# A fourth column block of the first layer's folds between the operand loads and the first scores

**Trace summary.** One profiled execution on the slowest core, in us unless ns is written; L12 is line 12 of the kernel. 1 busy time (PEld: TensorE's weight loads), 2 busy tenths in 40 slices (PEclk: granted clock), 3 DMA queues, 4 the chain that ended last, 5 costly groups with the idle time before them and its releaser, 6 DMA issues. The chain is left out here.

```text
span 2774.7 us, 42251 instructions
## 1 busy us (share of the span) xinstructions
PE 2339.2 (84%) x15634; PEld 1383.1 (50%) x15634; DVE 1931.3 (70%) x4990; ACT 1410.1 (51%) x2817; POOL 669.1 (24%) x844
## 2 busy tenths in 40 slices
PE   7897889878899777897889877888888897989887
PEld 4443445535455343453555534645455554656555
DVE  2755766797477978569766686787567774688587
ACT  4365444435534433343565666656565656656531
POOL 0010012000021011210034313354334533344222
PEclk9799999989999887998989878999999998999899
DMA  6545132212412123220302212121122212111000
GB/s 181 125 112 126 49 76 59 42 28 57 116 29 58 34 50 69 75 43 25 75 15 53 65 27 66 25 51 38 43 36 53 54 34 53 26 36 29 9 1 16
DMA packets 102673, 149.64 MB, mean 54 GB/s; under 512 B 11963, under 2 KB 90147, under 8 KB 95843
## 3 DMA queue, kind: packets, MB, share of 16 engines
q1 hardware_dynamic: 102466, 146.94, 22.7%
HBM read 97.88 MB, written 49.02 MB: 53 GB/s over the span
## 5 line engine op out<-in xcount | busy, mean ns | idle before, releaser
L1995 ACT ACTIVATE prob<-bank 128x512 f32<-128x512 f32 x576 | 323.8, 602 | 314.4 <-PE bank L1051 158.5
L2033 ACT ACTIVATE prob<-prob 128x512 f32<-128x512 f32 x576 | 341.4, 629 | 81.6 <-DVE prob L1572 80.6
L1518 DVE CUSTOM_DVE_ANT_0 bank<-bank,mask_qk 128x128 f32<-128x128 f32 (+3 forms) x512 | 245.3, 504 | 87.3 <-PE bank L1034 86.3
L2265 POOL TENSOR_TENSOR prob<-prob,Y 128x256 f32<-128x256 f32 (+1 forms) x320 | 205.0, 652 | 330.8 <-ACT prob L2033 324.0
L1034 PE MATMUL bank<-SK,SQ 102*128 102x512 bf16 (+3 forms) x768 | 215.6, 355 | 61.3 <-issue 16.5
L1051 PE MATMUL bank<-SQ,SK 105*128 105x512 bf16 (+3 forms) x768 | 229.0, 345 | 22.5 <-DVE row_max L1518 9.4
L1572 DVE TENSOR_SCALAR prob<-bank 128x512 int32<-128x512 int32 x288 | 194.1, 681 | 72.1 <-PE bank L1121 72.0
L1246 PE MATMUL bank<-arena 128*128 128x385 f32 (+2 forms) x576 | 228.4, 523 | 18.2 <-DMA arena<-A_dram 13.5
L1275 PE MATMUL bank<-arena 128*128 128x256 f32 (+2 forms) x880 | 232.8, 390 | 0.7 <-DVE row_max L1518 0.5
L1331 PE MATMUL bank<-arena 128*128 128x352 f32 x512 | 192.2, 509 | 25.8 <-ACT arena L1930 25.3
L1121 PE MATMUL bank<-SQ,SK 96*128 96x512 bf16 (+3 forms) x768 | 193.4, 342 | 10.3 <-ACT prob L2028 4.9
(11 more groups left out here) (229 smaller groups left out, 4591.4 us busy)
## 6 DMA issues: line engine op xcount, KB each, us to landing
qk_dram<-qk_parts SPq DMA_DIRECT2D x128, 192.0 KB, 2.8
SQ<-qk_dram SPq DMA_DIRECT2D x32, 384.0 KB
SK<-qk_dram SPq DMA_DIRECT2D x32, 384.0 KB
SQ<-qk_dram SPq DMA_DIRECT2D x32, 256.0 KB
SK<-qk_dram SPq DMA_DIRECT2D x32, 256.0 KB
A_dram<-arena SPq DMA_DIRECT2D x48, 154.0 KB
VO_dram<-arena SPq DMA_DIRECT2D x48, 154.0 KB
arena<-A_dram SPq DMA_DIRECT2D x4, 1232.0 KB, 11.7
```

Of the source, the lines that this page charges most:

```text
L1518: masked = e.tensor_tensor_reduce(bank[:, 0:width], bank[:, 0:width], mask_qk[:, HALF - width:HALF], 1.0, NEG, ALU.add, ALU.max, to)
L1995: e.activation(prob[number % NPROB][:, :], bank[:, :], ACT.Exp).then_inc(scalar_emptied, 1)
L2033: e.activation(pr, pr, ACT.Square, bias=EPS_POW / 2, scale=0.5).then_inc(squared, 1)
L2265: e.tensor_tensor(mine, mine, factors, ALU.mult).then_inc(diag_decayed, 1)
```

**Starting point.**

| | before |
|---|---|
| time, median of 3 runs | 2781.82 us (2776.0 to 2783.64) |
| profiled execution | 2776.05 us, span 2774.7 us |
| PE busy over the span | 2339.2 us (84%) |
| DVE busy | 1931.3 us (70%) |
| ACT busy | 1410.1 us (51%) |
| POOL busy | 669.1 us (24%) |
| PE busy, 65 to 78 us | 0.01 of 13.00 us, granted clock 0.58, DMA share 0.96 |
| PE busy, 78 to 107 us | 25.24 of 29.00 us, granted clock 0.62, DMA share 0.73 |
| DVE busy, 78 to 107 us | 24.76 of 29.00 us |
| PE busy, 107 to 150 us | 42.56 of 43.00 us, granted clock 0.99, DMA share 0.22 |

**Reference program.**

```python
x = x + _L0_attn_ref(_layernorm(x), w_attn, w_proj)        # 16 heads of 16, causal, ALiBi
x = x + _L0_xattn_ref(_layernorm(x), ctx_768, Wq, Wk, Wv, Wo, bo)
x = x + _L0_ffn_ref(_layernorm(x), w_gate, w_up, w_down)   # ternary weights
...                                                        # the second layer

def _L0_xattn_ref(x, context, Wq, Wk, Wv, Wo, bo):         # 16 heads of 64
    q, k, v = heads(x @ Wq), heads(context @ Wk), heads(context @ Wv)
    scores = jnp.einsum('bhid,bhjd->bhij', q, k) * scale
    attn = jax.nn.softmax(scores, axis=-1)
    out = jnp.einsum('bhij,bhjd->bhid', attn, v)
    return out.transpose(0, 2, 1, 3).reshape(...) @ Wo + bo
```

**Change tried.** Block 3 of the first layer's folds leaves the stream that is merged with the first batch's attention, and stands as a whole in the list after the loads of the first two groups. The cost of the merged stream goes down by one block. (In the kernel before, `fold_steps(0, 3, 3)` is empty.)

```diff
     phases = [(chained(opening_steps(), first_layer_steps(0)), opening + round0,
-               chained(fold_steps(0, 3), ternary_steps()), weights0 - 3 * FOLD)]
+               chained(fold_steps(0, 4), ternary_steps()), weights0 - 4 * FOLD)]
...
     order += [("load", 0), ("load", 1)]
-    ... + [step for step, _ in fold_steps(0, 3, 3)]
+    ... + [step for step, _ in fold_steps(0, 3, 4)]
```

More of the change, by code:

```diff
@@ L506, in schedule @@
     order = [step for step, _ in statistics_steps("a", 0, 0, 0, NT, 0)] + [step for step, _ in merged((front_steps(0, 0), FRONT0, 0.0, 1.0), (fold_steps(0, 0, 3), 3 * FOLD, 0.0, 1.0))]
-    order += [("load", 0), ("load", 1)] + [step for step, _ in fold_steps(0, 3, 3)]
+    order += [("load", 0), ("load", 1)] + [step for step, _ in fold_steps(0, 3, 4)]
     for attention, cost_a, other, cost_b in phases:
```

**After the run.** Change in run time: +0.8%.

The changed kernel takes 2801.09 us (median of 6 runs, 2798.1 to 2805.03), the kernel before 2779.48 us beside it (median of 6, 2773.29 to 2783.75). The ratio is 1.008, with a 95% interval of 1.0064 to 1.0095: slower by 22.2 us (1.008 - 1 of 2779.48; 17.8 to 26.4 by the interval; the two medians lie 21.6 us apart). The profiled execution took 2805.03 us, its span is 2803.7 us.

What follows compares the result with a forecast made beforehand. No engine is full where the change acts; ScalarE's wait for queued stores holds TensorE. The first score comes 26 us later, about 5 us come back: net 21 us slower, 2803 us, range 2791 to 2811.

Steps and rivals of the forecast that it cites:

- TensorE stops near 71 us, at block 4's first `fold_A`: Before the first scores, block 4's fold_A waits for a fold_kv copy behind the fold_V copies; TensorE stops near 71 us.
- The stores land at about 97.88 us, whatever the block's place: Block 3's fold_A stores queue behind operand loads and three 1 MB loads of x; ScalarE resumes at 97.88 us.
- First score near 104.3, 26 us later: From 97.88: ScalarE copies 2.4, 0.6, 0.85, then TensorE fold_A 0.7, values 1.89; first score near 104.3, not 78.13.
- All that follows shifts with it: The maxima behind the first score, and everything after, shift with its 26 us delay.
- About 5 us come back from the work moved out of a full stretch: Fold work moved to the gap leaves a stretch where TensorE is 99% busy; about 5 us come back.
- Each `fold_V` copy reuses the buffer of a `fold_A` of its block: On ScalarE, each fold_V copy needs the store of a fold_A of its block landed, because it reuses that buffer.
- The way named for the other side: Stores land before the loads of x finish, ScalarE free by 78 us: 5 us faster, 2777 us; over 0.3% faster: 0.05.

Runs made afterwards that it cites:

- a run as fast as the kernel before: Kernel before with block 3's four fold_A put behind the operand loads, its fold_V left in place: 2774.17 us against 2776.4, ratio 1.0001.

**Why the prediction was right, and which of its steps were not.**

A block of the folds is two `fold_kv`, then four `fold_A` and four `fold_V`. Each step is a product on TensorE and a copy on ScalarE; those of `fold_A` and `fold_V` also end in a store to DRAM. The change put block 3 behind the loads of the first scores' operands, which SyncE issues together with three 1 MB loads of x.

The main cause of the loss (2801.09 us against 2779.48; 22.2 us by the ratio) is one wait. Block 3's `fold_V` copies, now early in ScalarE's order, waited 33.67 us for `fold_A` stores that stood behind the operand loads and the loads of x. The copy of block 4's `fold_kv` stood behind them, TensorE waited 30.39 us for that, and the first score started at 104.93 us instead of 78.13. With the order of work on TensorE, VectorE and ScalarE kept and only the queue ahead of the stores shortened (second operand load and loads of x behind the block), the wait was 11.81 us and the kernel took 2778.06 us, a ratio of 1.0009 (0.9996 to 1.0021) to the kernel before. With the block's `fold_A` in the gap and its `fold_V` left where they were, it took 2774.17 us, a ratio of 1.0001.

- *TensorE stops near 71 us, at block 4's first `fold_A`.* Right: it stopped at 69.94, at that step.
- *The stores land at about 97.88 us, whatever the block's place.* Right: the first landed at 96.82. The copies were made by 63.15, far earlier, but the queue was the same.
- *First score near 104.3, 26 us later.* Right: 104.93, 26.8 later, with the terms 2.22 for four `fold_V` copies, 0.59 for the values and 0.86 for a `fold_kv` copy. That it came within 0.6 us is in part luck, as slips of opposite sign cancelled. `fold_A` took 1.39 us and the values 3.62 where 0.7 and 1.89 were put: between 78 and 107 us the granted clock was 0.51 of full speed, the lower level of 1.2 GHz. Against that, ScalarE was free 1.1 us earlier than reckoned.
- *All that follows shifts with it.* Right: the maxima of the first group of heads end 27.4 us later and those of the ninth group, near 640 us, 24.6 later. Behind that the two traces drift apart, to 32.5 us at the sixteenth group and 29.0 at the end; a run as fast as the kernel before was also 10.5 us late at its sixteenth group.
- *About 5 us come back from the work moved out of a full stretch.* Not settled. From the 27.4 us at the first group to the measured 22.2 (17.8 to 26.4) it would be 5.2, with room for 1.0 to 9.6. But the two traces, of one execution each, show only 2.8 us come back by the ninth group, and nothing at the end of the span. The gap filled without the wait was worth nothing that could be measured: two more `fold_A` in it gave a ratio of 1.0001 (0.9987 to 1.0016).
- *Each `fold_V` copy reuses the buffer of a `fold_A` of its block.* Wrong. The two have buffers of their own and share only the semaphores that count the stores. The forecast came out because that shared count makes the copy wait for the `fold_A` store all the same. With the copy waiting for its own buffer's last store alone, it ran at 66.95 us, and the scores began at 78.25. Even so the loss did not go: the copy of block 4's first `fold_A` held ScalarE for 25.87 us, until 100.07, for block 3's stores, TensorE stopped after five scores, and the kernel still took 2795.79 us against 2778.69, a ratio of 1.0069 (1.0046 to 1.0092). At least 13.8 us of that wait are for a buffer in use; the store that ended it was one that the buffer did not need.

The way named for the other side, stores that land before the loads of x are through, did not happen in this kernel. Made to happen, by moving only the loads of x behind the block so that the stores landed ahead of them, it gave 2790.39 us against 2776.4 and not a gain: the operand loads alone still held ScalarE for 20.70 us.

**What to carry to other kernels.**

Work put into an idle stretch of an engine that waits for DMA may itself wait for that DMA queue. Here the `fold_A` products, whose stores were late too, cost nothing in the gap (a ratio of 1.0001), as nothing early in the order waited for those stores; the `fold_V` copies did, and with them the kernel lost 22.2 us. Ask of each step placed there what its copy waits for, and what stands behind that copy in its engine's order. Taking one such wait away may show only the next one: with the `fold_V` wait gone, ScalarE stood from 74.20 to 100.07 us a few steps on. And ask first what the gap is worth: filled without a wait it gave nothing that could be measured.

**What was not expected of the hardware.**

Issuing was itself a long wait. SyncE needed 15.49 us to issue three loads of 1 MB right behind the two operand loads (0.40, 5.93 and 9.08 us), and 4.33 us for the same three when they came behind the block at 89.42. The stores behind them, ready since 63 us, were not issued before 87.00. The Trainium skill, "DMA: Bandwidth & Descriptors", section "Issuing engines are not separate DMA queues", calls the time to initiate a DMA "usually small relative to the DMA itself". In this trace it was not: 9.08 us for the last load, beside 18.2 us from the start of its issue to its landing. What made the issue so long no run separates.
